# Column norms of batch 0 as two fp32r products, split by VectorE

**Profiler page.** How to read it: one execution, slowest core, us unless ns; L and a number is a source line. 1 busy time by engine, 2 the same in 40 slices (tenths; PEclk the granted TensorE clock), 3 DMA queues, 4 the chain that set the end, 5 groups by cost and what they waited for, 6 DMA issues and landing times.

```text
span 77.6 us, 1198 instructions
## 1 busy us (share of the span) xinstructions
PE 74.1 (95%) x457; PEld 65.5 (84%) x457; DVE 59.7 (77%) x99; ACT 41.3 (53%) x75; POOL 18.4 (24%) x29
## 2 busy tenths in 40 slices
PE   3999999999999999999999999999999999999970
PEld 1399979997999977789998888999888899988870
DVE  1079994999999999999976799993799999274440
ACT  6399999998877996533626222282333335410000
POOL 6200036899999980000000000000000000000000
DMA  0999992003034530000000000000000000003334
GB/s 20 316 341 370 362 402 81 8 0 68 0 68 101 106 68 0 0 0 8 4 0 0 0 0 0 0 0 8 0 0 0 0 0 0 0 0 135 135 135 135
DMA packets 6213, 5.57 MB, mean 72 GB/s; under 512 B 3520, under 2 KB 4288, under 8 KB 6208
## 3 DMA queue, kind: packets, MB, share of 16 engines
q1 hardware_dynamic: 6208, 5.51, 22.2%
HBM read 3.67 MB, written 1.05 MB: 61 GB/s over the span
## 4 chain that ended last, share of the span: by engine, by line
PE 95%; DVE 1%; issue 0%
PE bank L465 30%; PE bank L491 19%; PE bank L496 19%; PE bank L426 18%; PE bank L511 4%; PE bank L448 2%; PE bank L442 2%; PE bank L456 1%; DVE feat L385 0%; DVE zeros L388 0%; PE bank L459 0%
## 5 line engine op out<-in xcount | busy, mean ns | idle before, releaser
L491 PE MATMUL bank<-mix,t_tail 128*128 128x512 f32 (+2 forms) x68 | 17.7, 383 | 0.0
L496 PE MATMUL bank<-mix,t_head 128*128 128x512 f32 (+2 forms) x68 | 17.6, 381 | 0.0
L277 ACT ACTIVATE act_head<-feat 128x512 fp32r<-128x512 f32 x12 | 7.6, 632 | 16.8 <-DVE feat L373 16.8
L465 PE MATMUL bank<-wt_tail,act_head 128*128 128x256 f32 x64 | 16.5, 285 | 0.0
L465 PE MATMUL bank<-wt_head,act_head 128*128 128x256 f32 x64 | 16.4, 283 | 0.0
L496 PEld LDWEIGHTS bank<-mix,t_head 128*128 128x128 f32 x68 | 12.4, 188 | 2.3
L491 PEld LDWEIGHTS bank<-mix,t_tail 128*128 128x128 f32 x68 | 12.2, 188 | 2.2 <-ACT mix L249 0.2
L366 DVE TENSOR_TENSOR t_tail<-bank,t_head 128x512 fp32r<-128x512 f32 x16 | 10.7, 687 | 4.2 <-ACT t_head L270 4.1
L270 ACT ACTIVATE t_head<-bank 128x512 fp32r<-128x512 f32 x16 | 9.4, 595 | 5.8 <-PE bank L465 5.0
L465 PEld LDWEIGHTS bank<-wt_tail,act_head 128*128 128x128 f32 x64 | 12.2, 191 | 0.2
L465 PEld LDWEIGHTS bank<-wt_head,act_head 128*128 128x128 f32 x64 | 12.2, 191 | 0.1
(11 more groups left out here) (46 smaller groups left out, 87.6 us busy)
## 6 DMA issues: line engine op xcount, KB each, us to landing
xyz<-ctx_dram SPq DMA_DIRECT2D x8, 256.0 KB, 3.9
feat<-x_dram SPq DMA_DIRECT2D x2, 512.0 KB, 7.0
out_dram<-feat SPq DMA_DIRECT2D x3, 256.0 KB, 2.0
wt<-wt_dram SPq DMA_DIRECT2D x1, 512.0 KB, 5.7
out_dram<-feat SPq DMA_DIRECT2D x1, 192.0 KB, 1.9
left_t<-left SPq DMA_TRANSPOSE x6, 2.5
out_dram<-feat SPq DMA_DIRECT2D x1, 64.0 KB, 1.6
```

Of the source, the lines that this page charges most:

```text
L277: se.activation(act_head[:, b, t, :], feat[:, b, t, :], ACT.Prelu, alpha=SLOPE).then_inc(act_head_ready[b], 1)
L465: mm = pe.matmul(t_ps[b][m % H][:, j * D:(j + 1) * D], left_part[:, b, t, m * P:(m + 1) * P], right_part[:, layer, t, :], start=(start and ...
L491: pe.matmul(ps[:, cols], t_tail[:, b, m, t * P:(t + 1) * P], mix[:, b, m, cols], start=(m == 0), stop=False)
L496: mm = pe.matmul(ps[:, cols], t_head[:, b, m, t * P:(t + 1) * P], mix[:, b, m, cols], start=False, stop=(m == NT - 1))
```

**Timings so far.**

| | before |
|---|---|
| time, median of 3 runs (us) | 79.99 (79.65 to 80.27) |
| profiled execution, its own time (us) | 79.41 |
| its span (us) | 77.6 |
| granted TensorE clock | 1.00 |
| TensorE busy | 74.1 us (95%) |
| VectorE busy | 59.7 us (77%) |
| ScalarE busy | 41.3 us (53%) |
| GpSimd busy | 18.4 us (24%) |
| chain that ended last | TensorE 95%, VectorE 1% |

**Reference program.**

```python
sq = jnp.sum(xyz * xyz, axis=1)
d2 = sq[:, :, None] + sq[:, None, :] - 2.0 * jnp.einsum('bdn,bdm->bnm', xyz, xyz)
_, idx = jax.lax.top_k(-d2, 8)
# four times, with points (2, 256, 512):
p = jnp.where(points >= 0, points, 0.01 * points)
g = jnp.take_along_axis(p[:, :, None, :], idx_t, axis=3)
c = jnp.einsum('oi,bin->bon', w_center[i], p)
gn = jnp.einsum('oi,bikn->bokn', w_neighbor[i], g)
points = (c + gn.sum(axis=2)) / 9.0 + points
```

**Patch.** The summed squares of batch 0 are split by VectorE into a head in fp32r (a copy) and a tail (a subtraction), and the one fp32 product with the matrix of ones becomes two fp32r products that add up in the same bank. These stand after two of the four row tiles of the last contraction tile, no longer ahead of all four. ScalarE's copy of the norms moves behind two of its copies of Gram blocks. GpSimd fills one more matrix of ones. Batch 1 keeps its fp32 product.

```diff
--- before.py
+++ after.py
@@ -60,6 +60,8 @@
         gram2 = sb("gram2", [P, B, NT, N])
         rank = sb("rank", [P, B, NT, N])
         squares = sb("squares", [P, B, CT, N])
+        sum_head = sb("sum_head", [P, N], FP32R)
+        sum_tail = sb("sum_tail", [P, N], FP32R)
         norms = sb("norms", [P, B, N])
         top = sb("top", [P, B * NT, KNN])
         left = sb("left", [P, B * NT, N], BF16)
@@ -77,6 +79,7 @@
         ident = sb("ident", [P, P])
         ident_bf = sb("ident_bf", [P, P], BF16)
         ones = sb("ones", [P, P])
+        ones_r = sb("ones_r", [P, P], FP32R)
         taken_bf = sb("taken_bf", [P, P], BF16)
         margin = sb("margin", [P, 1])
         zeros = sb("zeros", [P, N], BF16)
@@ -110,6 +113,8 @@
         squares_ready = [sem(f"squares_ready{b}") for b in range(B)]
         pairs_ready = [sem(f"pairs_ready{b}") for b in range(B)]
         square_sums_ready = [sem(f"square_sums_ready{b}") for b in range(B)]
+        sum_head_ready = sem("sum_head_ready")
+        sum_tail_ready = sem("sum_tail_ready")
         norms_done = [sem(f"norms_done{b}") for b in range(B)]
         norms_copied = [sem(f"norms_copied{b}") for b in range(B)]
         ve_rank_ready = [sem(f"ve_rank_ready{b}") for b in range(B)]
@@ -156,6 +161,7 @@
         @block.gpsimd
         def _(pool):
             pool.memset(ones[:, :], 1.0).then_inc(consts_ready, 1)
+            pool.memset(ones_r[:, :].bitcast(FP32), 1.0).then_inc(consts_ready, 1)
             pool.memset(margin[:, :], -MARGIN).then_inc(consts_ready, 1)
             for m in (ident, ident_bf, taken_bf):
                 pool.memset(m[:, :], 0.0).then_inc(const_step, 1)
@@ -286,9 +292,9 @@
             xyz_heads(1, range(CT))
             square(1, 0)
             square(1, 1)
-            half_norms(0)
             own_copy(0, 3)
             own_copy(0, 0)
+            half_norms(0)
             own_copy(0, 1)
             square(1, 2)
             own_copy(0, 2)
@@ -301,7 +307,7 @@
             half_norms(1)
             for r in ENDING:
                 own_copy(1, r)
-            se.wait_ge(consts_ready, 5)
+            se.wait_ge(consts_ready, 6)
             turned_copy(0, 0)
             rows(1)
             t_heads(0, FIRST)
@@ -394,6 +400,11 @@
             add_squares(2, 3, pairs_ready[0])
             ve.wait_ge(pairs_ready[0], 2)
             add_squares(0, 2, square_sums_ready[0])
+            ve.wait_ge(square_sums_ready[0], 1)
+            ve.tensor_copy(sum_head[:, :], squares[:, 0, 0, :]).then_inc(sum_head_ready, 1)
+            ve.wait_ge(sum_head_ready, 1)
+            ve.tensor_tensor(sum_tail[:, :], squares[:, 0, 0, :], sum_head[:, :].bitcast(FP32),
+                             ALU.subtract).then_inc(sum_tail_ready, 1)
             xyz_tails(1, range(CT))
             for r in range(NT):
                 choose(0, r)
@@ -443,6 +454,14 @@
                                       ident[:, :])
                 tr.then_inc(mirror_done[b], 1)
 
+            def split_norms():
+
+                pe.wait_ge(sum_head_ready, 1)
+                pe.matmul(norms_ps[0][:, :], ones_r[:, :], sum_head[:, :], start=True, stop=False)
+                pe.wait_ge(sum_tail_ready, 1)
+                pe.matmul(norms_ps[0][:, :], ones_r[:, :], sum_tail[:, :], start=False,
+                          stop=True).then_inc(norms_done[0], 1)
+
             def column_norms(b):
                 pe.wait_ge(square_sums_ready[b], 1)
                 pe.matmul(norms_ps[b][:, :], ones[:, :], squares[:, b, 0, :], start=True,
@@ -518,9 +537,10 @@
                 gram_part(0, 0, r, 2)
             gram_tiles(0, 1)
             gram_tiles(0, 2)
-            pe.wait_ge(consts_ready, 5)
-            column_norms(0)
-            gram_tiles(0, 3, ENDING)
+            pe.wait_ge(consts_ready, 6)
+            gram_tiles(0, 3, ENDING[:2])
+            split_norms()
+            gram_tiles(0, 3, ENDING[2:])
             mirror(0, 0)
             gram_tiles(1, 0, [0])
             mirror(0, 1)
```

**Outcome.** The edit cost 2.2% of the run time.

The changed kernel takes 81.98 us (median of 4 runs, 81.13 to 82.16) against 80.09 us for the kernel before (4 runs, 79.65 to 80.27): a ratio of 1.022, 95% interval 1.016 to 1.028. It is slower by about 1.9 us.

The account below looks back on a forecast made before the run. TensorE was taken as the whole chain, VectorE nearly as full. TensorE's 0.40 us gain ends in waiting; -0.06 plus VectorE's 0.1 to 0.4 us delay gives 0.0 to +0.3, hence 80.05 us, range 79.6 to 80.5.

Parts of the forecast that it names:

- 0.40 us would go from TensorE's chain: On TensorE, two fp32r products taking 0.46 us replace the 0.86 us fp32 product, shortening its chain by 0.40 us.
- lose this again in waiting for VectorE: TensorE arrives at the activation tails 0.40 us earlier and waits there for VectorE.
- The subtraction was to add about 0.72 us: On VectorE, ahead of the four subtractions from 9.19 us: the added subtraction waits for the copy and adds about 0.72 us.
- the copy 0.4 to 0.72: On VectorE, the added copy costs about 0.4 us if cheap as writing zeros, 0.72 if dear as other passes.
- together 1.1 or 1.4: On VectorE, copy and subtraction together add 1.1 or 1.4 us, set against 1.03 us of idle time.
- VectorE's unbroken run of work: VectorE's work from 12.71 to 39.06 us, predicted to come 0.1 to 0.4 us later.
- idle time of 1.03 us: VectorE's wait before its first rank subtraction at 12.71 us, taken to absorb 1.03 us of the added work.
- a slack of 0.06 us: At the activation tails, the spare time between VectorE's write ending at 39.06 and TensorE's start at 39.37: about 0.06 us.
- The 0.25 us: Time from a write's end (27.00) to the matmul needing it (27.25), used to work out the slack at the activation tails.

**Why the prediction was wrong.**

The prediction said 80.05 us, range 79.6 to 80.5: practically no change. Measured were 81.98 against 80.09 us, a ratio of 1.022 (1.016 to 1.028).

The main cause is a collision of VectorE with GpSimd. The copy and the subtraction that split the norms move VectorE's four tails of batch 1's coordinates 1.19 us back, into the time when GpSimd adds batch 1's squares. One tail is held until GpSimd's pass is done and takes 1.78 instead of 0.69 us, so the four take 3.58 instead of 2.49. VectorE then never catches up: from there to the activations of block 1 its instructions follow each other without a gap but for one stand-still of 0.46 us. TensorE waits 0.99 us for the third rank subtraction, which frees the bank of batch 1's fp32 product and for which it did not wait before, and 0.58 us in block 1, where it had waited 0.09. With GpSimd's pass held back until the tails are made, the changed kernel took 80.66 against 79.97 us (ratio 1.008); the split alone, its result read by nobody, added to the kernel before took 81.71 us, and 80.72 us with GpSimd held back. The collision is thus worth 1.0 to 1.1 of the 1.9 us.

The Trainium skill, page "SBUF — State Buffer", section "SBUF: two separate sides", states that VectorE and GpSimd share one pair of ports under an exclusive lock held for a whole instruction, and that a VectorE instruction with two SBUF inputs takes it against a GpSimd instruction that reads SBUF. The traces agree: both passes here have two SBUF inputs, the held tail ends 0.54 us after GpSimd's addition, and GpSimd's addition takes 1.78 us where 1.33 is its time alone.

Point by point:

- Two fp32r products of 0.23 us each were to replace the fp32 product of 0.86, so 0.40 us would go from TensorE's chain. Right: with the two products reading operands that were there already, and no split, the kernel took 79.53 against 79.97 us. That TensorE would lose this again in waiting for VectorE was right too: with GpSimd held back, the split takes 80.66 us with the two fp32r products and 80.72 with the fp32 product kept.
- The subtraction was to add about 0.72 us and the copy 0.4 to 0.72, together 1.1 or 1.4. Right: 1.19 us together, and the copy took 0.43.
- VectorE's unbroken run of work, from its first rank subtraction (12.71) to the end of the last activation tail of its first updates (39.06), was to come 0.1 to 0.4 us later. This is the step that failed. It moved four passes by 1.2 us at the unchanged price of 0.60 us each and set them against an idle time of 1.03 us, without asking who else would be at work in the place they moved to: the held tail put 1.09 us on top. In the trace of the kernel before, GpSimd's addition at 11.03 took 1.79 us, 0.46 above the 1.33 of the same pass later, which already hinted that the two engines wait for each other.
- TensorE was to be caught by VectorE at the activation tails, with a slack of 0.06 us. Right in kind: VectorE is a second chain as long as TensorE's. But the place and the sum are off. The 0.25 us taken for the time from a write to the matmul that needs it lay ahead of a matmul (at 27.25) that follows the one before it without a gap; where TensorE does wait, it starts 0.05 to 0.06 us after the write. With that the slack at the tails was about 0.25 us. At the heads just ahead of them it was nil: TensorE had waited 0.09 us there before the change. The two errors nearly cancel, so that the slack near zero came out right by luck. TensorE is also caught earlier, at the fp32 product of batch 1.
- The number of instructions in VectorE's list was put at no cost of its own. Two one-column instructions at its start, where it is idle for 2.7 us, made the kernel before take 80.51 against 80.07 us (ratio 1.005, 1.002 to 1.008), with VectorE standing still for 0.46 us some 36 us later. All five kernels measured with two more VectorE instructions show this stand-still at the same instruction; the kernel before and the one with the two products but no split do not. If its cost adds to the rest, that is 0.4 us of the 1.9 (0.2 to 0.6 by the interval).
- What is left, 1.008 less 1.005 or about 0.3 us, fits the split's 1.19 us being longer than the 1.03 us of idle time, and that idle time no longer taking up late loads. With the products alone VectorE's additions came 1.23 us late and its first rank subtraction only 0.41; in the changed kernel, late by 1.34 us, nothing was taken up. This share was not measured by itself, and the intervals of the two ratios overlap.

**What to carry to other kernels.**

Before work is given to an engine because it is idle there, shift everything that follows it on that engine and look at what the others do in the new place: here 1.2 us of work nearly fitted a gap of 1.0 us and still cost 1.1 us more, since a VectorE pass with two SBUF inputs met a GpSimd pass. An instruction that takes longer than its kind elsewhere in the same trace (1.79 against 1.33 us) can mark such a collision even where it costs nothing yet. And where one engine makes up the whole chain, find the engine that runs without a gap beside it: its idle time ahead of that run is the true slack, and it also takes up the scatter of the loads. Look for the first place where the two meet, and take the delay from a write to the next engine's start only where that engine was waiting.

**What was not expected of the hardware.**

VectorE stood still for 0.46 to 0.48 us before the third activation tail of the first block in all five kernels with two more instructions ahead of it, at 37.25 to 39.08 us, with its operands ready, whether the two were full passes or one column wide. The kernel before and the one with the products alone have no gap there. The traces hold one more sign. In all five a load of instructions, 8 KB on queue 14, starts 0.67 to 0.70 us after the delayed tail starts (39.75 against 39.08 us in the changed kernel). In the two kernels without the stand-still it starts 1.15 to 1.18 us after the same tail (37.48 against 36.30 before). This points to VectorE passing from one loaded stretch of its instruction list to the next, at a place that two more instructions shift. No run varied that, so the cause stays open.

ScalarE could start on batch 0's third tile at 5.12 us (with no wait for the load) to 6.45 us in the profiled executions of kernels whose loads are all the same.
